# A graph layer on one core: three of eighty gathers by single rows from two queues, byte offsets loaded up to 28 at a time, and the loop's copies of the transposes on VectorE

## The chip, the cores and the metric

The kernel runs on one core of one Trainium2 chip. The metric is the device time of one execution in microseconds, lower is better; the median of several runs is compared.

## The reference

Shapes are 12500 nodes of 64 numbers, 212500 edges sorted by destination, and 64 numbers for each edge, all float32. Cut to what matters:

```python
h = relu(layernorm(x))                                   # per node, 64 wide
msg_in = concatenate([h[src], edge_attr_64], axis=1)     # per edge, 128 wide
msg = relu(msg_in @ W_pre + b_pre)                       # 128x128
z_sum = segment_sum(msg, dst, 12500)
deg = segment_sum(ones, dst, 12500)
z = z_sum / maximum(deg, 1)
out = x + where(deg > 0, relu(z @ W_up + b_up) + h, h)   # 128 -> 64
```

`src` is random, so `h[src]` is a gather of 212500 rows of 256 bytes from a table in device memory.

## The kernel before

The 212500 edges are cut into 415 chunks of 512 edges (J = 4 tiles of 128 partitions) and a tail of 20. The table `h_table` is written first; the first 10 chunks gather raw `x` instead and are normalized on the spot. Ring buffers `comb[0..9]` hold one chunk each: columns 0 to 63 the gathered rows, 64 to 127 the edge numbers.

Each chunk goes through these steps. GpSimd issues one indirect DMA for each tile, four for a chunk (`gather`, L406 to L412), with the offsets in `src_idx`. SyncE loads the chunk's edges (`load_edges`, L244). TensorE transposes the four tiles into a PSUM bank (`turn`, L583). ScalarE copies the bank to `comb_t` in SBUF (`chunk`, L497). TensorE multiplies by `W_pre` (`multiply`, L589), VectorE takes the maximum with the negated bias and writes `msg` (L819), TensorE sums the messages over a window of 64 destinations with a one-hot matrix (`sum_window`, L599) that VectorE made (L812), and VectorE adds the window into `acc` (L829 to L834). Every 5 chunks ScalarE stages 150 finished nodes (`stage`, L502), TensorE projects them (L606, L607), VectorE finishes them (L840 to L852), and SyncE stores them and loads the next `x` and `h` (L310, L301, L302).

TensorE takes the steps in the order turn(n), multiply(n-1), sum_window(n-2), and VectorE in the order one_hot(n), message(n-1), add_window(n-2). Chunks 0 to 14 are written out; the other 400 run in 40 passes of 10 chunks (RING). In 39 of these passes one tile of the ten chunks' forty, tile 3 of the chunk with u = 2, is not gathered by GpSimd but fetched row by row: 64 rows by SyncE and 64 by ScalarE, each row one DMA of 256 bytes (`fetch_rows`, L228 to L233). SyncE loads the 128 node numbers of that tile into `row_idx` (L324). Each queue fetches 8 rows after each of eight chunks (`ROW_AT`), and before each 8 rows it loads 8 node numbers into registers (L229).

What holds the queues together: GpSimd refills a ring buffer when the chunk that had it ten chunks before has been turned; SyncE's edges wait for the same. SyncE loads offsets for 5 chunks (L240) after the gathers that used the buffer have landed (L289). ScalarE fetches the rows of the next pass's tile between its copies. TensorE's turn of the chunk with the row tile waits for all 128 rows. So each of GpSimd, SyncE, ScalarE, and TensorE with VectorE can run several chunks apart from the others, and the slowest per pass sets the pace.

Of the kernel before, what the change touches and what calls it, by code (L numbers as in the profile page):

```python
# [5 lines left out]
def gnn_kernel(nc, x, src, dst, edge, W_pre, b_pre, W_up, b_up, out):  # L6
# [6 lines left out]
    P = 128  # L13
# [20 lines left out]
    BODIES = (STEPS - LAG) // 2  # L34
    assert LAG + 2 * BODIES == STEPS
# [5 lines left out]
    ROW_U = 2  # L41
    ROW_K = U + ROW_U
    ROW_J = J - 1
    ROW_HALF = P // 2
    ROW_AT = range(2, 10)
    ROW_CUTS = [q * ROW_HALF // len(ROW_AT) for q in range(len(ROW_AT) + 1)]
    ROW_DONE = 16 * ROW_HALF // 2
    assert all(sum(ROW_CUTS[q + 1] - ROW_CUTS[q] for q in range(h, len(ROW_AT), 2)) * 16 == ROW_DONE for h in range(2))
    assert ROW_K == (FIRST + ROW_U) % RING and ROW_U <= ROW_AT[0]

# [15 lines left out]
    assert LOOP_FIN * FIN + EXTRA * 2 * NP == N and G_FIN * 2 * NP == N and LOOP_FIN == 2 * BODIES  # L66
# [20 lines left out]
    src_tiles = src[0:TAIL0].rearrange("(c p j) -> c p j", p=P, j=J)  # L87
    src_steps = src[0:TAIL0].rearrange("(i u p j) -> i p u j", i=STEPS, u=U, p=P)
    edge_chunks = edge[0:TAIL0, :].rearrange("(c p j) f -> c p j f", p=P, j=J)
    x_main = x[0:MAIN, :].rearrange("(p k) f -> p k f", k=NK)  # L90

    h_table = nc.dram_tensor("h_table", [N, D], f32)
    h_main = h_table[0:MAIN, :].rearrange("(p k) f -> p k f", k=NK)

    with ExitStack() as ctx:
# [44 lines left out]
        row_idx = sb("row_idx", [1, P], i32)  # L140
# [56 lines left out]
        row_idx_in, row_loads_begun = sem("row_idx_in"), sem("row_loads_begun")  # L197
        act_rows_begun = sem("act_rows_begun")
        rows_by_sp, rows_by_act = ([sem(f"rows_by_{name}{h}") for h in range(2)] for name in ("sp", "act"))
# [38 lines left out]
        def _(sp):  # L238
# [29 lines left out]
            for n in range(2, RAW):  # L268
                load_edges(n, n)
            sp.dma_start(w_up[:, 0:D], W_up).then_inc(weights_in, 16)  # L270
# [25 lines left out]
            load_next_idx(2, 0, 1)  # L296
            for n in range(RAW, FIRST):
                load_next_edges(n, n % RING)
# [19 lines left out]
            def load_row_idx(i):  # L318

                if not isinstance(i, int) or i > 1:  # L320
                    for h in range(2):
                        sp.wait_ge(rows_by_act[h], ROW_DONE * (i - 1))
                    sp.sem_inc(row_loads_begun, 1)
                sp.dma_start(row_idx[:, :].unsqueeze(2), src_tiles[bass.ds(RING * i + (FIRST + ROW_U), 1), :, ROW_J:ROW_J + 1],  # L324
                             allow_slow_non_contiguous=True).then_inc(row_idx_in, 16)

            def load_body_edges(i, u, with_rows=True):
                load_next_edges(RING * i + (FIRST + u), (U + u) % RING)
                if with_rows and u in ROW_AT:
                    q = u - ROW_AT[0]  # L330
                    if q == 0:
                        sp.wait_ge(row_idx_in, 16 * i)
                        sp.sem_inc(row_loads_begun, 1)
                    fetch_rows(sp, mybir.EngineType.SP, ROW_CUTS[q], ROW_CUTS[q + 1], rows_by_sp[q % 2])

            for i in range(2):
                load_next_idx(LAG + 2 * i, 1, i + 1)
                if i > 0:
                    load_row_idx(i)
                for u in range(U):  # L340
                    load_body_edges(i, u, i > 0)
                if i == 0:
                    load_more()
                else:
                    load_part(2 * i - 1, 1)
                load_next_idx(LAG + 2 * i + 1, 0, i + 2)
                for u in range(U, RING):
                    load_body_edges(i, u, i > 0)
                if i == 0:
                    load_part(0, 0)  # L350
                else:
                    store_result(0, 0)
                    load_next_part(2, 0)
            with sp.Fori(2, BODIES) as i:
                load_next_idx(2 * i + LAG, 1, i + 1)
                load_row_idx(i)
                for u in range(U):
                    load_body_edges(i, u)
                store_result(2 * i - 3, 1)
                load_next_part(2 * i - 1, 1)  # L360
                load_next_idx(2 * i + (LAG + 1), 0, i + 2)
                for u in range(U, RING):
                    load_body_edges(i, u)
                store_result(2 * i - 2, 0)
                load_next_part(2 * i, 0)
# [9 lines left out]
            sp.wait_ge(stored[0], 16 * BODIES)  # L375
            sp.wait_ge(stored[1], 16 * BODIES)
# [18 lines left out]
        def _(pool):  # L395
# [27 lines left out]
            def gather_body(i, row_tile):  # L423
                pool.wait_ge(idx_in[1], 16 * i + 32)
                for u in range(U):
                    pool.wait_ge(turned, RING * i + (FIRST + u - (RING - 1)))
                    gather(U + u, h_table, src_idx[1][:, u, :], ROW_J if row_tile and u == ROW_U else J)
                pool.wait_ge(idx_in[0], 16 * i + 48)
                for u in range(U):
                    pool.wait_ge(turned, RING * i + (FIRST + U + u - (RING - 1)))  # L430
                    gather(u, h_table, src_idx[0][:, u, :])
# [27 lines left out]
        def _(act):  # L459
# [54 lines left out]
            act.wait_ge(h_stored, 16 * (len(PIECES) + 1))  # L514

            def body(i, with_rows):
                for u in range(RING):
                    chunk(RING * i + (FIRST + u), FIRST + u)
                    if with_rows and u in ROW_AT:
                        q = u - ROW_AT[0]  # L520
                        if q == 0:
                            act.wait_ge(row_idx_in, 16 * i + 16)
                            act.sem_inc(act_rows_begun, 1)
                        fetch_rows(act, mybir.EngineType.Activation, ROW_HALF + ROW_CUTS[q], ROW_HALF + ROW_CUTS[q + 1],
                                   rows_by_act[q % 2])
                    if u % U == 2:

                        act.wait_ge(added, RING * i + (FIRST + u - 2))
                        act.wait_ge(deg_added, RING * i + (FIRST + u - 2))
                        stage((2 * i + u // U) * FIN, HALF)  # L530
# [465 lines left out]
```

## Time and profile before

| what | value |
|---|---|
| median of 3 runs | 2067.79 us (2066.71 to 2069.07) |
| the profiled execution, its own time | 2070.14 us |
| its span in the trace | 2068.3 us |
| busy: PE / DVE / ACT / POOL | 63% / 46% / 15% / 75% |
| mean granted clock of TensorE over the span | 0.789 |
| GpSimd gathers | 1581 from `h_table`, 40 from `x` |
| row DMAs | 2496 from SyncE, 2496 from ScalarE |

In the profile PE is TensorE, DVE VectorE, ACT ScalarE, POOL GpSimd and SP SyncE; a q behind the name (SPq) is the engine's instruction queue, whose register and DMA-issuing instructions are not counted as busy. So ACT's 15% says nothing of how full its queue is, and SP has no busy time at all: both are read from their instructions' starts.

### The profile page before, as it was taken

The page shows a single profiled execution, that of the slowest core. Times are in us where ns is not written, and L with a number is a line of the kernel's source. Part 1 is how long each engine was busy: PE and PEld are TensorE (multiplying, and loading weights), DVE is VectorE, ACT ScalarE, POOL GpSimd, SP SyncE. Part 2 cuts the span into 40 slices and gives each one's busy share as a digit, 9 for nine tenths or more (in the row PEclk, how much of TensorE's full clock was granted, in tenths as well). Part 3 has the DMA queues.
Part 4 walks back from the last instruction along what each step waited for, and adds up shares of the span by engine and source line. Part 5 has one row for each costly group of instructions (what it writes and reads, how often), then busy time and mean ns, then how long its engine had stood idle before and what let it go on. Part 6 is the DMA issues. An engine that isn't in the chain of part 4 may idle for free.

```text
span 2068.3 us, 48986 instructions
## 1 busy us (share of the span) xinstructions
PE 1302.7 (63%) x8994; PEld 1233.5 (60%) x8994; DVE 961.3 (46%) x2750; ACT 319.7 (15%) x587; POOL 1550.9 (75%) x1630
## 2 busy tenths in 40 slices
PE   1855656666666666666656565666666666666666
PEld 0855556666565666656656555665656566656566
DVE  7834444444444444444445444444444444444444
ACT  6511111111111111111111111111111111111111
POOL 7777777777777777777777777777777777777774
PEclk9977787787878777787777877778787877787877
DMA  6323223332323232222323222223232322223221
GB/s 177 87 52 58 59 57 59 60 62 57 60 57 59 57 59 60 57 59 57 60 57 60 57 59 58 59 60 62 57 59 57 59 58 59 59 57 60 57 59 30
DMA packets 384518, 127.15 MB, mean 61 GB/s; under 512 B 357185, under 2 KB 357451, under 8 KB 384411
## 3 DMA queue, kind: packets, MB, share of 16 engines
q1 hardware_dynamic: 327598, 73.02, 16.7%
q0 software_dynamic: 51904, 53.23, 13.3%
q10 hardware_dynamic: 4992, 0.65, 0.2%
q8 instruction: 8, 0.13, 0.0%
q14 instruction: 16, 0.13, 0.0%
HBM read 120.32 MB, written 6.40 MB: 61 GB/s over the span
## 4 chain that ended last, share of the span: by engine, by line
SPq 67%; issue 21%; POOL 5%; DVE 2%; PE 2%; ACT 1%; DMA 1%; ACTq 1%; POOLq 0%; DVEq 0%
SPq L233 34%; SPq L229 13%; SPq L244 11%; POOL comb L409 5%; SPq L240 2%; SPq L310 2%; SPq L301 2%; SPq L302 1%; SPq L324 1%; ACT nodes L474 1%; DVE stats L707 1%; PE bank L589 1%; SPq L293 1%; ACTq L233 0%; PE bank L599 0%
## 5 line engine op out<-in xcount | busy, mean ns | idle before, releaser
L409 POOL DMA_INDIRECT comb<-h_table,src_idx x1581 | 1509.1, 955 | 483.9 <-issue 475.0
L589 PE MATMUL bank<-w_pre,comb_t 128*128 128x128 f32 x3320 | 571.5, 327 | 282.7 <-ACT comb_t L497 280.2
L819 DVE TENSOR_TENSOR msg<-bank,b_neg 128x512 f32<-128x512 f32 x415 | 286.3, 690 | 979.7 <-PE bank L589 958.9
L589 PEld LDWEIGHTS bank<-w_pre,comb_t 128*128 128x128 f32 x3320 | 512.0, 235 | 332.2 <-ACT comb_t L497 304.7
L599 PE MATMUL bank<-onehot,msg 128*128 128x64 f32 x3320 | 515.9, 310 | 0.6 <-DVE msg L819 0.6
L599 PEld LDWEIGHTS bank<-onehot,msg 128*128 128x128 f32 x3320 | 510.1, 234 | 1.4 <-DVE msg L819 1.3
L583 PE MATMUL bank<-ident,comb 128*128 128x128 f32 x1660 | 313.8, 323 | 305.3 <-DMA comb<-h_table 289.3
L497 ACT ACTIVATE comb_t<-bank 128x512 f32<-128x512 f32 x415 | 242.0, 593 | 1295.7 <-PE bank L583 790.5
L583 PEld LDWEIGHTS bank<-ident,comb 128*128 128x128 f32 x1660 | 242.4, 183 | 311.5 <-issue 302.2
L829 DVE TENSOR_REDUCE deg_win<-onehot 128x64 f32<-128x256 f32 x415 | 244.9, 590 | 49.9 <-issue 10.7
L812 DVE TENSOR_TENSOR onehot<-iota,rel_cols 128x256 f32<-128x256 f32 x415 | 176.4, 425 | 9.0 <-issue 8.8
L606 PE MATMUL bank<-w_up,sums 128*75 128x65 f32 x324 | 58.7, 274 | 151.0 <-ACT sums L502 151.0
L606 PEld LDWEIGHTS bank<-w_up,sums 128*75 128x75 f32 x324 | 41.3, 173 | 162.6 <-ACT sums L502 159.8
L832 DVE TENSOR_TENSOR acc<-acc,bank 128x64 f32 x415 | 88.7, 214 | 25.9 <-PE bank L599 24.2
L502 ACT ACTIVATE sums<-acc 128x300 f32 (+2 forms) x81 | 37.1, 458 | 408.6 <-DVE acc L834 243.2
L834 DVE TENSOR_TENSOR acc<-acc,deg_win 128x64 f32 x415 | 94.2, 227 | 5.1
L607 PE MATMUL bank<-b_last,sums 128*75 128x65 f32 x324 | 55.2, 264 | 0.0
L409 POOL DMA_INDIRECT comb<-in_x_dram,src_idx x40 | 40.0, 999 | 13.9 <-issue 11.9
L607 PEld LDWEIGHTS bank<-b_last,sums 128*75 128x75 f32 x324 | 43.1, 180 | 0.0
L844 DVE SCALAR_TENSOR_TENSOR upd<-bank,deg_inv 75x128 f32<-75x128 f32 (+1 forms) x82 | 23.5, 287 | 2.8
L848 DVE TENSOR_TENSOR res<-upd,xh 75x128 f32<-75x128 f32 x80 | 23.1, 289 | 2.8
L474 ACT ACTIVATE nodes<-nodes,shift,rstd 128x64 f32<-128x64 f32 x68 | 23.0, 425 | 3.3 <-DVE shift L737 3.3
(96 smaller groups left out, 151.5 us busy)
## 6 DMA issues: line engine op xcount, KB each, us to landing
comb<-in_edge_attr_dram SPq DMA_DIRECT2D x415, 128.0 KB
comb<-h_table ACTq DMA_DIRECT2D x2496, 0.2 KB
comb<-h_table SPq DMA_DIRECT2D x2496, 0.2 KB
comb<-h_table,src_idx POOLq DMA_INDIRECT x1581
x_part<-in_x_dram SPq DMA_DIRECT2D x80, 37.5 KB
h_part<-h_table SPq DMA_DIRECT2D x80, 37.5 KB
out_dram<-res SPq DMA_DIRECT2D x80, 37.5 KB
nodes<-in_x_dram SPq DMA_DIRECT2D x3, 768.0 KB, 10.0
```

Of the source, the lines that this page charges most:

```text
L229: nodes_read = nc.values_load_multi_w_load_instructions(row_idx[0:1, first:past], engines=[kind], min_val=0, max_val=N - 1, skip_runtime_b ...
L233: eng.dma_start(comb[ROW_K][p:p + 1, ROW_J, 0:D], h_table[bass.ds(node, 1), :]).then_inc(landed, 16)
L244: sp.dma_start(comb[k][:, :, D:F], edge_chunks[bass.ds(n, 1), :, :, :].rearrange("c p j f -> (c p) j f")).then_inc(edge_in[k], 16)
L409: pool.indirect_dma_start(out=comb[k][:, j, 0:D], out_offset=None, in_=table[:, :], in_offset=bass.IndirectOffsetOnAxis(ap=index[:, j:j + ...
L497: act.activation(comb_t[k % 2][:, :, :], ps_t[k % 2][:, :].rearrange("p (j e) -> p j e", j=J), ACT.Copy).then_inc(evacuated, 1)
L583: last = pe.transpose(ps_t[k % 2][:, j * P:(j + 1) * P], comb[k][:, j, :], ident[:, :])
L589: last = pe.matmul(ps_m[k % 2][:, j * F:(j + 1) * F], comb_t[k % 2][:, j, :], w_pre[:, :], start=True, stop=True)
L599: last = pe.matmul(ps_w[k % 2][:, 0:WIN], msg[k % 2][:, j, :], onehot[k % U][:, j, :], start=(j == 0), stop=(j == J - 1))
L606: pe.matmul(o, sums[:, 0, q, 0:p], w_up[:, :], start=True, stop=False)
L812: dve.tensor_tensor(onehot[k % U][:, :, :], iota[:, 0:WIN].unsqueeze(1).broadcast_to([P, J, WIN]), rel.unsqueeze(2).broadcast_to([P, J, WI ...
L819: dve.tensor_tensor(msg[k % 2][:, :, :], ps_m[k % 2][:, :].rearrange("p (j f) -> p j f", j=J), b_neg[:, :].unsqueeze(1).broadcast_to([P, J ...
L829: dve.tensor_reduce(deg_win[:, :], onehot[k % U][:, :, :].rearrange("p j w -> p w j"), AX.X, ALU.add).then_inc(deg_summed, 1)
```

## The change

A pass now holds 20 chunks (SB = 4 steps of 5, SC = 20), and 20 passes run. In 19 of them three tiles of eighty are fetched by rows, those of the chunks with u = 3, 10 and 17. SyncE fetches 52 rows of each and ScalarE 76, spread in groups of 4 to 16 rows over all chunks. A table of byte offsets is made once: SyncE loads the source numbers of the row tiles, VectorE multiplies them by 256, SyncE stores them as `row_table`; each tile's 128 offsets are then loaded into `row_at`, and a queue loads up to 28 of them into registers with one instruction. A row's DMA takes its register as a byte offset, with no arithmetic ahead. In the loop the copy of the transposed bank to `comb_t` is made by VectorE; ScalarE keeps it for chunks 0 to 14 and for the tail.

```diff
-    ROW_U = 2
-    ROW_HALF = P // 2
-    ROW_AT = range(2, 10)
+    ROW_U = (3, 10, 17)
+    ROW_SP = 52
+    ROW_LOAD = 28
...
+            cuts = [first + 4 * (q * ((past - first) // 4) // (to - u)) for q in range(to - u + 1)]
+                    loaded = end = max(c for c in cuts[q + 1:most + 1] if c - cuts[q] <= ROW_LOAD)
...
-        def fetch_rows(eng, kind, first, past, landed):
-            nodes_read = nc.values_load_multi_w_load_instructions(
-                row_idx[0:1, first:past], engines=[kind], min_val=0, max_val=N - 1,
-            for p, node in zip(range(first, past), nodes_read):
-                eng.dma_start(comb[ROW_K][p:p + 1, ROW_J, 0:D], h_table[bass.ds(node, 1), :]).then_inc(landed, 16)
+        def load_offsets(kind, r, first, past):
+            offsets = nc.values_load_multi_w_load_instructions(
+                row_at[r][0:1, first:past], engines=[kind], min_val=0, max_val=(N - 1) * D * 4,
+        def fetch_rows(eng, offsets, r, first, past, landed):
+            for p in range(first, past):
+                eng.dma_start(comb[slot][p:p + 1, ROW_J, 0:D].bitcast(mybir.dt.uint8),
+                              h_bytes[bass.ds(offsets[p], D * 4)].rearrange("(a b) -> a b", a=1)).then_inc(landed, 16)
...
+            def load_rows_at(i, r):
+                if not isinstance(i, int) or i > 1:
+                    sp.wait_ge(rows_by_sp[r], ROW_BY_SP * (i - 1))
+                    sp.wait_ge(rows_by_act[r], ROW_BY_ACT * (i - 1))
+                sp.dma_start(row_at[r][:, :], row_table[bass.ds(i, 1), r * P:(r + 1) * P]).then_inc(row_at_in[r], 16)
...
+            def body(i):
+                for u in range(SC):
+                    act.wait_ge(turned, SC * i + (FIRST + u + 1))
+                    rows_part(i, u)
...
+            dve.tensor_scalar(row_off[:, :, :], row_src[:, :, ROW_J::J], float(D * 4), None, ALU.mult
+                              ).then_inc(row_off_made, 1)
...
+            def evacuate(n, k):
+                dve.wait_ge(turned, n + 1)
+                dve.wait_ge(multiplied, n - 1)
+                dve.tensor_copy(comb_t[k % 2][:, :, :], ps_t[k % 2][:, :].rearrange("p (j e) -> p j e", j=J)
+                                ).then_inc(evacuated, 1)
...
                     one_hot(n, k)
+                    evacuate(n, k)
                     message(n - 1, k - 1)
```

SyncE's queue in the loop, before: after a chunk's edges (`comb` from `edge`) come the load of 8 node numbers and, for each row, one register instruction (ISA) and one DMA, eight times; the first of these pairs is shown.

```order
L293 REGISTER_ALU
L244 ISA
L244 DMA comb<-in_edge_attr_dram 128x4x64
L332 REGISTER_ALU
L229 TENSOR_LOAD row_idx
L233 ISA
L233 DMA comb<-h_table 1x64
```

The same place after the change, two chunks long:

```order
L367 REGISTER_ALU
L253 TENSOR_LOAD row_at
L261 DMA comb<-h_table 1x256 x4
L323 REGISTER_ALU
L273 ISA
L273 DMA comb<-in_edge_attr_dram 128x4x64
L261 DMA comb<-h_table 1x256 x8
```

The load stands once for several groups of rows, and no register instruction stands between the rows' DMAs.

VectorE in the loop before, one chunk (`onehot` for chunk n, `msg` for n-1, the rest for n-2):

```order
L812 TENSOR_TENSOR onehot<-iota,rel_cols 128x256
L819 TENSOR_TENSOR msg<-bank,b_neg 128x512
L823 ISA
L823 TENSOR_LOAD base_ok
L823 ISA x2
L828 REGISTER_ALU
L829 TENSOR_REDUCE deg_win<-onehot 128x64
```

And after, the same chunk of the pass:

```order
L861 TENSOR_TENSOR onehot<-iota,rel_cols 128x256
L866 REGISTER_ALU
L867 REGISTER_ALU
L868 COPY comb_t<-bank 128x512
L874 TENSOR_TENSOR msg<-bank,b_neg 128x512
L878 ISA
L878 TENSOR_LOAD base_ok
L878 ISA x2
L884 TENSOR_REDUCE deg_win<-onehot 128x64
```

The copy of a whole bank stands between the one-hot matrix and the message; it was ScalarE's L497 before.

## Rows read from the trace of the kernel before

**Rows 1.** The page: the chain's shares by engine, and GpSimd's group (its columns: busy, mean ns, idle before).

```profile
SPq 67%; issue 21%; POOL 5%; DVE 2%; PE 2%; ACT 1%; DMA 1%; ACTq 1%; POOLq 0%; DVEq 0%
...
L409 POOL DMA_INDIRECT comb<-h_table,src_idx x1581 | 1509.1, 955 | 483.9 <-issue 475.0
```

**Rows 2.** Line L409: min/median/max ns, and GpSimd's idle time before it by cause.

```profile
L409 POOL DMA_INDIRECT comb<-h_table,src_idx x1581: 940/944/1235, 57.6 to 2047.7; - x198
...
  issue: 486.8, 1596
  PE bank L583: 7.0, 23
```

**Rows 3.** Timeline of GpSimd (start, us): the first gathers of chunks 185 and 205.

```profile
919.26 0.94 POOL L409 DMA_INDIRECT comb<-h_table,src_idx  x1 [0.30 <-issue]
...
1017.40 0.94 POOL L409 DMA_INDIRECT comb<-h_table,src_idx  x1 [0.30 <-issue]
```

**Rows 4.** Line L324, once per pass, from 900 to 1900 us; then waits of SyncE's queue.

```profile
L324 SPq DMA_DIRECT2D row_idx<-in_src_dram x21: 607/612/617, 901.7 to 1883.9; - x21
```

```profile
SPq L244 <- PE bank L583: 24.6, 11, 5.2
```

**Rows 5.** Line L233, the rows: min/median/max ns of each instruction, both queues.

```profile
L233 ACTq DMA_DIRECT2D comb<-h_table x2496: 213/213/634, 113.7 to 2017.8; - x192
L233 SPq FUSED_REGOPS  x2496: 37/37/51, 114.6 to 2027.7; - x192
L233 SPq MOVE comb<-h_table x2496: 29/29/42, 114.7 to 2027.8; - x192
L233 SPq DMA_DIRECT2D comb<-h_table x2496: 219/225/311, 114.8 to 2027.8; - x192
```

**Rows 6.** Timeline from 1000 to 1050 us: eight rows from the first start to the last end.

```profile
1014.68 3.12 SPq L233 DMA_DIRECT2D comb<-h_table  x8
...
1024.19 3.03 ACTq L233 DMA_DIRECT2D comb<-h_table  x8
```

**Rows 7.** Register loads: eight numbers (L229), and one number (L374, L544).

```profile
L229 ACTq TENSOR_LOAD <-row_idx x312: 710/721/939, 112.8 to 2013.9; - x156
L229 SPq TENSOR_LOAD <-row_idx x312: 702/969/1021, 113.2 to 2023.8; - x156
```

```profile
L374 SPq TENSOR_LOAD <-n_outside x1: 558/558/558, 2065.8 to 2065.8; - x1
```

```profile
L544 ACTq TENSOR_LOAD <-n_outside x1: 467/467/467, 2060.1 to 2060.1; - x1
```

**Rows 8.** The page: TensorE's turn and what ended most of its waits.

```profile
L583 PE MATMUL bank<-ident,comb 128*128 128x128 f32 x1660 | 313.8, 323 | 305.3 <-DMA comb<-h_table 289.3
```

**Rows 9.** Timeline of TensorE: two turns while it catches up; one chunk's three steps earlier.

```profile
2043.14 0.61 PE L583 MATMUL bank<-ident,comb 128*128 128x128 f32 x4
...
2045.31 0.61 PE L583 MATMUL bank<-ident,comb 128*128 128x128 f32 x4
```

```profile
1018.42 1.06 PE L583 MATMUL bank<-ident,comb 128*128 128x128 f32 x4
...
1019.73 2.08 PE L589 MATMUL bank<-w_pre,comb_t 128*128 128x128 f32 x8 [0.25 <-ACT comb_t L497]
...
1021.60 1.81 PE L599 MATMUL bank<-onehot,msg 128*128 128x64 f32 x8
```

**Rows 10.** The page: ScalarE's copy of a transposed bank.

```profile
L497 ACT ACTIVATE comb_t<-bank 128x512 f32<-128x512 f32 x415 | 242.0, 593 | 1295.7 <-PE bank L583 790.5
```

**Rows 11.** Timeline from 864 to 867 us: a one-hot matrix on VectorE and the gather beside it.

```profile
864.91 0.41 DVE L812 TENSOR_TENSOR onehot<-iota,rel_cols 128x256 f32<-128x256 f32 x1
864.92 1.23 POOL L409 DMA_INDIRECT comb<-h_table,src_idx  x1 [0.30 <-issue]
```

**Rows 12.** Timeline of the end: the last tile's gather, and the message after its turn.

```profile
2047.66 0.94 POOL L409 DMA_INDIRECT comb<-h_table,src_idx  x1 [0.30 <-issue]
...
2052.57 0.69 DVE L819 TENSOR_TENSOR msg<-bank,b_neg 128x512 f32<-128x512 f32 x1 [3.59 <-PE bank L589]
```

More of the change, by code:

```diff
@@ L33, in gnn_kernel, with row_parts @@
     FIRST = LAG * U
-    BODIES = (STEPS - LAG) // 2
-    assert LAG + 2 * BODIES == STEPS
+    SB = 4
+    SC = SB * U
+    BODIES = (STEPS - LAG) // SB
+    assert LAG + SB * BODIES == STEPS and SC % RING == 0 and LAG % 2 == 1 and SB % 2 == 0
     MIDDLE = BODIES // 2
     PAIRS = RAW // 2
-    ROW_U = 2
-    ROW_K = U + ROW_U
+    ROW_U = (3, 10, 17)
+    ROW_TILES = len(ROW_U)
     ROW_J = J - 1
-    ROW_HALF = P // 2
-    ROW_AT = range(2, 10)
[L46 to L49, printed above, removed]
+    ROW_SP = 52
+    ROW_LOAD = 28
+    ROW_BY_SP, ROW_BY_ACT = 16 * ROW_SP, 16 * (P - ROW_SP)
+    def row_parts(first, past, ahead):
+        parts = {}
+        for r, (u, to) in enumerate(zip(ROW_U, ROW_U[1:] + (ROW_U[0] + SC,))):
+            cuts = [first + 4 * (q * ((past - first) // 4) // (to - u)) for q in range(to - u + 1)]
+            loaded = first
+            for q in range(to - u):
+                at, end = (u + q - ahead) % SC, None
+                if cuts[q] == loaded:
+                    most = min(to - u, q + SC - at)
+                    loaded = end = max(c for c in cuts[q + 1:most + 1] if c - cuts[q] <= ROW_LOAD)
+                parts[at] = (r, cuts[q], cuts[q + 1], end)
+        return parts
+    SP_PARTS, ACT_PARTS = row_parts(0, ROW_SP, 0), row_parts(ROW_SP, P, RING)
+    assert len(SP_PARTS) == SC and all((U + u) % RING not in (U - 1, RING - 1) for u in ROW_U)
     NK = N // P
@@ L327, in load_body_edges @@
[L327 to L353, printed above, removed]
@@ L366, in _ @@
+            load_body(0)
+            sp.wait_ge(row_table_stored, 16)
+            load_body(1)
+            with sp.Fori(2, BODIES) as i:
+                load_body(i)
+            for u in range(ROW_U[0]):
+                rows_part(BODIES, u)
             load_next_part(LOOP_FIN - 1, 1)
@@ L422, in _, with gather_body @@
                 gather(n % RING, h_table, src_idx[0][:, n % U, :])
[L423 to L431, printed above, removed]
+            def gather_body(i, with_rows):
+                for t in range(SB):
+                    k = (LAG + t) % 2
+                    pool.wait_ge(idx_in[k], 16 * (SB // 2) * i + 16 * ((LAG + t) // 2 + 1))
+                    for u in range(t * U, (t + 1) * U):
+                        pool.wait_ge(turned, SC * i + (FIRST + u - (RING - 1)))
+                        gather((U + u) % RING, h_table, src_idx[k][:, u % U, :], ROW_J if with_rows and u in ROW_U else J)
             gather_body(0, False)
@@ L627, in body @@
             def body(i):
-                for u in range(RING):
-                    n, k = RING * i + (FIRST + u), FIRST + u
-                    turn(n, k % RING, i + (2 if u < U else 3), i if u == ROW_U else 0)
+                for u in range(SC):
+                    n, k = SC * i + (FIRST + u), FIRST + u
+                    uses = SC // RING * i + (k // RING + 1)
+                    rows = [r for r in range(ROW_TILES) if (ROW_U[r] - u) % RING == 0]
+                    if rows and (not isinstance(i, int) or i > 0):
+                        r = rows[0]
+                        tiles = (SC // RING * J - 1) * i + (J * (k // RING + 1) + (0 if u >= ROW_U[r] else 1))
+                        if u == ROW_U[r]:
+                            pe.wait_ge(rows_by_sp[r], ROW_BY_SP * i)
+                            pe.wait_ge(rows_by_act[r], ROW_BY_ACT * i)
+                        turn(n, k % RING, uses, tiles)
+                    else:
+                        turn(n, k % RING, uses)
                     multiply(n - 1, k - 1)
```

141 lines of the change are left out of this document (83 added, 58 removed).

## The prediction

> **What bounds the kernel now.** I read the busy table first, then the waits, and only then the chain, because the chain misleads here. It gives 67% to SyncE's queue [rows 1]: an engine that never waits is a chain all by itself when followed back. GpSimd is the one to test against it. Its 1581 gathers sit 0.30 us apart, and of the idle time in front of them all but 7.0 us is its own issue time [rows 1, 2]. So GpSimd waits for nobody. 78 gathers, two passes of 39, take 1017.40 - 919.26 = 98.1 us [rows 3], 1.258 us each. SyncE's queue is full too: its pass takes (1883.9 - 901.7) / 20 = 49.1 us, also 98.2 us for two, and its edges waited for TensorE only 24.6 us in the whole run [rows 4]. Both run at one pace, side by side. TensorE does wait, 289.3 us in all, for the row tile [rows 8], but it has room: when it has work it turns a chunk every 2045.31 - 2043.14 = 2.2 us [rows 9] against 4.9 us in which GpSimd gathers one. The effect of the change is therefore worked out per 20 chunks and for each queue apart; the largest of these sums sets the new pace.
>
> **GpSimd.** 39 passes x 1 tile were left out before, 19 x 3 = 57 now, so 18 gathers go: 1563 of `h_table` remain. At 1.25 us each (944 + 300 ns, [rows 2, 3]) that is 22.5 us; a pass of 20 chunks falls from 98.1 to 96.9 us.
>
> **SyncE.** Eight rows take 3.12 us to the end of the last issue [rows 6], so a row's stride before is (3.12 - 0.225) / 7 = 0.414 us. It holds 0.037 + 0.029 + 0.225 us of instructions [rows 5] and so three gaps of 0.041. The register instruction goes with one gap: 0.336 us. If only its own 0.037 went, 0.377; if nothing were saved because the DMA's issue paces the row, 0.414. I take 0.336, as all three are issued one after the other on one queue. Rows: 3 x 52 x 0.336 = 52.4 us. Loads: six per pass, three of 24 and three of 28 offsets. Eight numbers cost 0.969 us, one 0.558 [rows 7], 0.059 for each further one; ScalarE's pair 0.721 and 0.467 gives 0.036. For 26: 1.62 to 2.03; proportional to the number, 26 x 0.121 = 3.15. I take 1.8, between the two slopes, and 0.03 of gap: 6 x 1.83 = 11.0 (at the high end 19.1). The rest of its pass before is 49.1 - 64 x 0.414 - 8 x 1.0 = 14.6 us; without the load of the node numbers (0.61 [rows 4] and 0.4 of registers and a wait) 13.6, twice 27.2, less one branch of 0.4, plus three loads of `row_at` at some 0.9 each: 29.5. Sum 52.4 + 11.0 + 29.5 = 92.9 us. Ends: 92 and 101; with rows at 0.414 it is 105.1.
>
> **ScalarE.** It gives up the copy, so its rows no longer delay what TensorE multiplies. Its row stride is (3.03 - 0.213) / 7 = 0.402 [rows 5, 6], less the same 0.078: 0.324; 228 x 0.324 = 73.9 us. Eleven loads of 12 to 28 offsets, 20.7 on average: 0.721 + 12.7 x 0.036 = 1.18, with a gap 1.21 x 11 = 13.3 (if a load costs the same for any number 8.3, if in proportion 20.9). Twenty waits, four stages and a branch, some 0.2 for a chunk: 4.2. Sum 91.4 us, ends 86 and 99.
>
> **TensorE and VectorE.** VectorE gains 20 copies. No copy from PSUM by VectorE of this size is in the trace; ScalarE's takes 0.593 [rows 10], VectorE's own instruction on the same bank shape 0.69 [rows 12]. At 0.65: 46% of 97 us is 45, plus 13, 58 of 97 us. A single chunk then needs 2.2 + 0.65 = 2.9 us, still under 4.8. TensorE can be the slower of the two: with the clock at its lower level its three steps take 1.06 + 2.08 + 1.81 = 4.95 us [rows 9], just over the pace, at the higher one 2.2. The same chunks ran at both levels before (mean granted clock 0.79 of the span) and TensorE kept up with a long wait in each pass [rows 8], so I add nothing. GpSimd may in any case be slowed only when TensorE is ten chunks behind.
>
> **Start and end.** SyncE's store of the table and VectorE's one instruction on 20 partitions come after `h_table` is stored, and no gather waits for either: nothing. At the end the last gather starts at 2047.66 and the message behind its turn at 2052.57, VectorE having been idle for 3.59 us [rows 12]: the copy fits there and costs 0 to 0.7, I take 0.3. The last row tile is now chunk 412 instead of 407. SyncE issues its last 28 rows after the loop in 2 + 28 x 0.336 = 11 us, six chunks ahead of the turn, so it does not show.
>
> **The sum.** Passes: GpSimd 96.9, SyncE 92.9, ScalarE 91.4, VectorE 58. GpSimd stays the bound. The profiled execution took 2070.1 us; minus 22.5, plus 0.3, is 2047.9. It lies 2.3 above the median, so 2045.6 for a median: I say 2046.
>
> **The rivals.**
>
> (A) A row queue becomes the bound. If loads cost in proportion to their numbers, SyncE's pass is 101 us and each of 19 passes is 2.8 us longer than before: 2068 + 53 = 2121, slower. It decides from 98.2 us a pass, that is from (98.2 - 52.4 - 29.5) / 6 = 2.7 us for a load of 26, and between 96.9 and 98.2 it only eats the gain. For it: SyncE has only 4 us to spare in 97, and no load of more than eight numbers is in the trace. Against: one number alone costs 0.56, so most of a load is fixed. The Trainium skill, Runtime: NRT & Kernel Launch, section Instruction fetch mechanics, puts a register load at about 200 ns per register even in bulk; this trace has 0.121 on SyncE and 0.090 on ScalarE. By the page's figure a load of 26 would be 5.2 us and SyncE's pass 113.
>
> (B) VectorE's two-input instructions hold up gathers more often. The one-hot matrix at 864.91 overlaps the start of the gather at 864.92, and that gather takes 1.23 us instead of 0.944 [rows 11, 2]. Over all 1581 the mean is 955 [rows 1], so this costs 1581 x 0.011 = 17 us now, with VectorE's phase against GpSimd's scattered by ScalarE's rows. After the change TensorE and VectorE run in step with the gathers' landing, and a fixed phase can hit or miss every time. If every second chunk is hit for 0.25 us: 200 x 0.25 = 50, 33 more than now, 2079, slower. It decides from 17 + 22 = 39 us of such delay. If none is hit: 2046 - 17 = 2029.
>
> (C) The copy itself holds gathers up. If a gather that starts within the copy's 0.65 us waits for its end, as behind the one-hot matrix, the mean is 0.65 x 0.65 / (2 x 1.25) = 0.17 us for each of 400 copies: 68 us, 2114. Against it: the message instruction reads PSUM too and lasts 0.69 [rows 12]; if it held gathers that way, 415 of them at 0.19 would raise the mean gather by 50 ns, and it is 11 above the median [rows 1, 2]. [...]
>
> (D) The change doesn't do what it says for the rows: the register instruction goes, but the DMA's issue still takes 0.414. Then SyncE's pass is 105.1 and the time 2068 + 19 x 6.9 = 2199. Against it: a DMA's own issue lasts 0.225 [rows 5], the rest of the stride is the other two instructions and the gaps.
>
> **Chances.** GpSimd stays the bound with about the present collisions, 2036 to 2060: 58%. The same without collisions, 2029 to 2036: 7%. A queue or collisions eat part of the gain, 2060 to 2063.6: 5%; nearly all, 2063.7 to 2071.9: 7%. A or D beyond that: 11%; B: 9%; C: 3%. Faster by over 0.2% (about what a measurement of this kernel can tell from no change) is then 0.70, within it 0.07, slower 0.23. The range from 2030 to 2080 leaves out the lowest end of no collisions and the dear ends of A, C and D, under 2 in 10; it takes in B at half the chunks.
>
> **What would show it.** Right: gathers 0.30 us apart with no wait for TensorE, 77 of them in 96 to 97.5 us; SyncE's rows 0.33 apart and its queue waiting at L318 for landed gathers, once for each 5 chunks; loads of 24 to 28 at 1.6 to 2.0 us; L868 near 0.65 us and TensorE's waits at the multiply gone. Wrong: gathers waiting for a turn (then a queue or TensorE is the bound, and rows that arrive late name it); a mean gather above 0.98 us (B, or C if the long ones lie beside L868).

## The result, and the profile after

The kernel after takes 2106.95 us (2105.43 to 2108.32 in 4 runs), the kernel before 2067.26 in the same comparison: a ratio of 1.019, 95% interval 1.0178 to 1.0203. It is slower by 39.7 us, where 2046 was forecast. The profiled execution has a span of 2105.4 us.

First the page of the kernel after: the chain's shares by engine and by line, the queue that carries program code, and the groups of the gathers, the copy and TensorE's last step of a finished block.

```profile
ACTq 66%; issue 20%; POOL 6%; PE 3%; DVE 2%; ACT 1%; DMA 1%; DVEq 0%; POOLq 0%; SPq 0%
ACTq L261 51%; ACTq L253 14%; POOL comb L443 6%; ACT nodes L506 1%; PE bank L625 1%; PE bank L619 1%; DVE stats L753 1%; PE bank L642 0%; ACTq L563 0%; PE bank L635 0%; ACT sums L534 0%; DMA comb<-h_table,src_idx 0%; PE bank L643 0%; ACTq L564 0%; DMA nodes<-in_x_dram 0%
...
q14 instruction: 337, 2.76, 0.4%
...
L443 POOL DMA_INDIRECT comb<-h_table,src_idx x1563 | 1485.3, 950 | 521.7 <-issue 459.3
L868 DVE COPY comb_t<-bank 128x512 f32<-128x512 f32 x400 | 274.1, 685 | 680.5 <-PE bank L619 680.2
...
L642 PE MATMUL bank<-w_up,sums 128*75 128x65 f32 x324 | 76.9, 340 | 619.3 <-ACT sums L534 619.3
```

Two thirds of the chain are now ScalarE's queue: the row fetches (L261) and the loads of offsets (L253). The gathers are 18 fewer, as the change says, and a gather is no longer than it was (950 against 955 ns in [rows 1]), but GpSimd's idle time is up from 483.9 to 521.7 us. TensorE, which waited for landed data before [rows 8], now waits 619.3 us at L642 for ScalarE's staging copy L534.

The waits by engine, of GpSimd and then of SyncE's queue (us in total, times, longest):

```profile
POOL comb L443 <- issue: 471.2, 1540, 0.6
...
POOL comb L443 <- DMA src_idx<-in_src_dram: 39.3, 23, 3.7
...
POOL comb L443 <- PE bank L619: 25.1, 40, 2.8
```

```profile
SPq L319 <- DMA comb<-h_table,src_idx: 83.6, 10, 20.2
SPq L273 <- PE bank L619: 72.9, 41, 5.3
```

GpSimd stands still for 64 us in these two, where it waited 7.0 us before [rows 2]: for indices that SyncE brings late, and for slots that TensorE frees late.

How long a pass is, and what the queue does between two passes, is read from the branch at the end of its loop: ScalarE's is L574, SyncE's L396 (min/median/max ns, first and last start in us).

```profile
L574 ACTq COMPARE_BRANCH  x18: 44/50/50, 294.4 to 2009.5; - x18
```

```profile
L396 SPq COMPARE_BRANCH  x18: 48/54/54, 353.5 to 2056.1; - x18
```

ScalarE: (2009.5 - 294.4) / 17 = 100.9 us a pass; forecast was 91.4 of work in a pass of 96.9. Adding up the pauses ahead of instructions that wait gives 0.2 us a pass: its queue is full, with 100.7 us of work. SyncE: (2056.1 - 353.5) / 17 = 100.15 us, of which 3.0 waiting, so about 97 of work (forecast 92.9). Both are at or over GpSimd's 96.9.

One branch of ScalarE's loop in close view, from 1000 to 1120 us, and one in the kernel before (L532):

```profile
L574 ACTq FUSED_REGOPS  x2: 50/50/50, 1000.6 to 1100.9; - x2
...
L574 ACTq COMPARE_BRANCH  x1: 50/50/50, 1098.3 to 1098.3; - x1
```

```profile
L532 ACTq COMPARE_BRANCH  x1: 45/45/45, 1035.9 to 1035.9; - x1
L532 ACTq FUSED_REGOPS  x1: 50/50/50, 1036.1 to 1036.1; - x1
```

After: the branch starts at 1098.3 and the first instruction of the next pass at 1100.9, 2.6 us in which the queue does nothing and waits for no semaphore. Before: 0.2 us. The queue of instructions moves 337 packets after and moved 16 before, and the packets lie where the pauses are: in all 17 pauses at SyncE's branch and all 17 at ScalarE's one of them is under way. Within a pass there are four or five more pauses of about 0.3 us between two neighbouring rows.

What the queue's own instructions cost, from the lines of the loads and the rows:

```profile
L253 ACTq TENSOR_LOAD <-row_at x209: 942/1461/1940, 162.0 to 2061.5; - x105
L253 SPq TENSOR_LOAD <-row_at x114: 1787/1932/2146, 163.4 to 2056.2; - x114
```

```profile
L261 ACTq DMA_DIRECT2D comb<-h_table x4332: 213/214/707, 163.5 to 2072.3; - x197
L261 SPq DMA_DIRECT2D comb<-h_table x2964: 224/228/556, 165.5 to 2066.9; - x198
```

ScalarE's 11 loads a pass take 1.48 us each in the mean (forecast 1.18), and its rows stand 0.338 us apart in the mean (forecast 0.324). The pass is full by a sum of small things.

### The profile page after: what moved, and what is told of

It is laid out like the page before. It is cut to its first block, busy times and chain, and to the rows that moved or that the text cites. A ratio compares the mean times of both kernels' runs of the same rounds, so it can differ in the third digit from the quotient of the medians.

```text
span 2105.4 us, 48440 instructions
## 1 busy us (share of the span) xinstructions
PE 1263.7 (60%) x8994; PEld 1207.4 (57%) x8994; DVE 1165.7 (55%) x3151; ACT 94.0 (4%) x187; POOL 1527.4 (73%) x1612
## 4 chain that ended last, share of the span: by engine, by line
ACTq 66%; issue 20%; POOL 6%; PE 3%; DVE 2%; ACT 1%; DMA 1%; DVEq 0%; POOLq 0%; SPq 0%
ACTq L261 51%; ACTq L253 14%; POOL comb L443 6%; ACT nodes L506 1%; PE bank L625 1%; PE bank L619 1%; DVE stats L753 1%; PE bank L642 0%; ACTq L563 0%; PE bank L635 0%; ACT sums L534 0%; DMA comb<-h_table,src_idx 0%; PE bank L643 0%; ACTq L564 0%; DMA nodes<-in_x_dram 0%
## 5 line engine op out<-in xcount | busy, mean ns | idle before, releaser
L443 POOL DMA_INDIRECT comb<-h_table,src_idx x1563 | 1485.3, 950 | 521.7 <-issue 459.3
L868 DVE COPY comb_t<-bank 128x512 f32<-128x512 f32 x400 | 274.1, 685 | 680.5 <-PE bank L619 680.2
L625 PE MATMUL bank<-w_pre,comb_t 128*128 128x128 f32 x3320 | 557.3, 322 | 124.0 <-DVE comb_t L868 95.2
L635 PE MATMUL bank<-onehot,msg 128*128 128x64 f32 x3320 | 476.3, 293 | 1.1 <-DVE msg L874 1.1
L635 PEld LDWEIGHTS bank<-onehot,msg 128*128 128x128 f32 x3320 | 471.7, 219 | 1.6 <-DVE msg L874 1.6
L642 PE MATMUL bank<-w_up,sums 128*75 128x65 f32 x324 | 76.9, 340 | 619.3 <-ACT sums L534 619.3
L642 PEld LDWEIGHTS bank<-w_up,sums 128*75 128x75 f32 x324 | 55.8, 232 | 629.8 <-ACT sums L534 627.0
L534 ACT ACTIVATE sums<-acc 128x300 f32 (+2 forms) x81 | 37.1, 458 | 1960.6 <-issue 1804.1
L643 PE MATMUL bank<-b_last,sums 128*75 128x65 f32 x324 | 72.9, 328 | 0.0
L643 PEld LDWEIGHTS bank<-b_last,sums 128*75 128x75 f32 x324 | 59.4, 243 | 0.0
L907 DVE TENSOR_TENSOR xh<-x_part,h_part 75x128 f32<-75x128 f32 x80 | 22.6, 282 | 2.3 <-issue 2.3
```

What stands on the lines that cost most here:

```text
L443: pool.indirect_dma_start(out=comb[k][:, j, 0:D], out_offset=None, in_=table[:, :], in_offset=bass.IndirectOffsetOnAxis(ap=index[:, j:j + ...
L625: last = pe.matmul(ps_m[k % 2][:, j * F:(j + 1) * F], comb_t[k % 2][:, j, :], w_pre[:, :], start=True, stop=True)
L635: last = pe.matmul(ps_w[k % 2][:, 0:WIN], msg[k % 2][:, j, :], onehot[k % U][:, j, :], start=(j == 0), stop=(j == J - 1))
L642: pe.matmul(o, sums[:, 0, q, 0:p], w_up[:, :], start=True, stop=False)
L643: last = pe.matmul(o, sums[:, 1, q, 0:p], b_last[:, :], start=False, stop=True)
L868: dve.tensor_copy(comb_t[k % 2][:, :, :], ps_t[k % 2][:, :].rearrange("p (j e) -> p j e", j=J)).then_inc(evacuated, 1)
```

## The experiments

The theory that I took to the chip: **the queues are full**. ScalarE's work of 100.7 us a pass sets the pace, SyncE's 97 is next, and a part of both is program code fetched anew in every pass, since the loops are twice as long as before. The rivals: **the coupling** (TensorE's wait for the staging copy, which stands behind 8 to 16 rows, is the cost, whatever the queue's load), and **the copy** (VectorE's copy holds up gathers, or lengthens the loop of turn, copy and multiply).

Where a run's queues are told below as pass and work, the pass is the distance of two branches as above, and the work is the pass less the pauses ahead of waiting instructions. ScalarE's 100.7 us stand as 100.8 in some of the expectations.

### Longer loops alone

The kernel before, with every loop's body written twice. For SyncE:

```
-            with sp.Fori(2, BODIES) as i:
+            def sp_body(i):
...
+            with sp.Fori(1, BODIES // 2) as m:
+                sp_body(2 * m)
+                sp_body(2 * m + 1)
```

> The kernel before, with every loop body written twice (so one pass of each loop is 20 chunks, as in the kernel after) and nothing else changed: the same instructions in the same order, only the loops are longer than they were. If longer loops have their code fetched anew in each pass, about 2.6 us at the branch back and some 0.3 us at each further piece of code, as the trace of the kernel after suggests, SyncE's queue, which has no slack (98.2 us of work in 20 chunks), grows by about 3.5 us per pass of 20 chunks, and 19 passes give about 65 us: about 2130 us. If the pauses at the branch of the kernel after have another cause, the time stays at 2067 us.

2120.9 us (2120.2 to 2124.9), ratio 1.0262 (1.0244 to 1.0279): 53 us slower for the same instructions in the same order. The branch of SyncE's loop in it, all of them, and then the one between 1000 and 1120 us:

```profile
L366 SPq COMPARE_BRANCH  x19: 48/54/58, 261.1 to 2083.8; - x19
...
L366 SPq COMPARE_BRANCH  x1: 54/54/54, 1071.4 to 1071.4; - x1
L366 SPq FUSED_REGOPS  x1: 65/65/65, 1074.1 to 1074.1; - x1
```

A pass of 20 chunks takes (2083.8 - 261.1) / 18 = 101.3 us against twice 49.1, without any wait: 3.1 us more, and the pause at the branch is 2.7 us, 2.4 more than one had before. 18 passes of 3.1 us are 56. The instructions' own work did not change, so what a longer loop costs by itself is shown: 3 us a pass. That it is the fetch of code is read from the pause, which waits for no semaphore, and from the instruction queue: 266 packets against 16, with one under way in each of the 18 pauses at SyncE's branch, and none at any branch of that loop in the kernel before. I had said 65, from 3.5 us a pass.

### Two of three tiles by rows

The third tile goes back to GpSimd; nothing else of the change is undone.

```
+    ROW_FETCHED = 2
...
+                if r >= ROW_FETCHED:
+                    return
...
-                ... ROW_J if with_rows and u in ROW_U else J)
+                ... ROW_J if with_rows and u in ROW_U[:ROW_FETCHED] else J)
```

> The kernel after with two of its three tiles of eighty taken by rows; the third is gathered by GpSimd again, as every other tile. Copies on VectorE and the offsets' loads are as in the kernel after. Theory (ScalarE's and SyncE's queues are full in the kernel after): ScalarE's work falls from 100.8 us a pass to about 70, SyncE's to about 75, GpSimd has 78 gathers a pass (98.1 us) and is the bound: about 2068 us. Rivals: if VectorE's copy holds up GpSimd's gathers, or the copy's place in VectorE's order lengthens the loop of turn, copy and multiply, the time stays above 2085 us, since both are still there.

2068.3 us, ratio 1.0 (0.9991 to 1.001), as expected. Its chain and its gathers:

```profile
POOL 62%; issue 22%; PE 4%; DMA 3%; SPq 3%; ACTq 2%; DVE 2%; POOLq 1%; ACT 1%; DVEq 0%
...
L446 POOL DMA_INDIRECT comb<-h_table,src_idx x1582 | 1503.5, 950 | 483.9 <-issue 477.4
```

GpSimd is the bound again, at 97.9 us a pass of 78 gathers; ScalarE works 69 and SyncE 71 of them. So VectorE's copy, which is in this run, costs nothing that shows while GpSimd is the bound.

### Fewer rows, everything else kept

```
+    ROW_OUT = (36, 76)
...
             for p in range(first, past):
-                eng.dma_start(comb[slot][p:p + 1, ...
+                if not ROW_OUT[0] <= p < ROW_OUT[1]:
+                    eng.dma_start(comb[slot][p:p + 1, ...
```

> The kernel after without the fetches of rows 36 to 75 of each of the three tiles (16 of SyncE's 52 rows and 24 of ScalarE's 76 in a tile): 48 and 72 fetches less a pass, so these rows of the tiles keep old content, and the output is not the reference's. All waits, loads of offsets, copies and gathers stay. Theory (full queues): ScalarE's work falls from 100.8 us a pass to about 77, SyncE's from 97.3 to about 80, GpSimd's 77 gathers (96.9 us) bound, and the forecast of 2046 us comes true within 6 us. Rivals: if the copy on VectorE holds up gathers, or the wait for ScalarE's staging copy is what costs apart from the rows' work, most of the 40 us stays: over 2075 us.

2043.7 us (2042.4 to 2045.5), ratio 0.9885 (0.9868 to 0.9901). Chain, gathers, and ScalarE's branch (L576 here):

```profile
POOL 70%; issue 23%; DVE 2%; PE 2%; POOLq 1%; ACT 1%; DMA 1%; DVEq 0%; SPq 0%; ACTq 0%
...
L445 POOL DMA_INDIRECT comb<-h_table,src_idx x1563 | 1488.1, 952 | 478.2 <-issue 473.8
```

```profile
L576 ACTq COMPARE_BRANCH  x18: 44/50/50, 288.1 to 1932.7; - x18
```

A pass is (1932.7 - 288.1) / 17 = 96.7 us where it was forecast at 96.9, and the time is what the forecast said of a kernel that GpSimd bounds. ScalarE's work is 70 us and SyncE's 76. The order of the code, the copy's place and all waits are those of the kernel after. What is gone is work of the two queues, and some more of it than was meant: three of ScalarE's 11 loads a pass went too, and SyncE's loop, now 364 instructions, pauses 0.24 us at its branch in place of 2.6. The copy falls as a rival, since it is still there. The coupling is not decided by this run: fewer rows stand ahead of the staging copies, and TensorE's wait for them (L644 here) fell as well, from 619.3 to 20.2 us. The next run takes it alone. The bill against the kernel after: 17 passes of ScalarE are 1715.1 - 1644.6 = 70.5 us shorter, the first one ends 6.3 us earlier, and 12 of it come back at the end, where the queues no longer matter: 64.8 us of span.

### The staging copy ahead of the rows

```
+                    if u % U == 2:
+                        act.wait_ge(added, ...)
+                        act.wait_ge(deg_added, ...)
+                        stage((SB * i + u // U) * FIN, HALF)
                     rows_part(i, u)
```

> The kernel after with ScalarE's staging copy ahead of the rows of its step instead of behind them; same work. Theory (ScalarE's queue is full, 100.8 us a pass): where the staging copy stands in a full queue moves nothing: 2107 us within 5. Rival (TensorE's 619 us of waits for the staging copy are the cost, because it stands behind 8 to 16 rows, up to 5.5 us): with that wait gone the time falls by 20 us or more.

2098.0 us (2096.9 to 2101.1), ratio 1.0147 (1.013 to 1.0164): 9 us less than the kernel after, more than the 5 that I allowed and less than half of what the rival needs. The page's row of the wait:

```profile
L642 PE MATMUL bank<-w_up,sums 128*75 128x65 f32 x324 | 74.8, 333 | 563.0 <-ACT sums L534 555.2
```

TensorE still waits 555 us for the staging copy, wherever it stands, since ScalarE's pass is still 100.65 us with next to no wait: the wait is what a full queue looks like from TensorE, and not the cause. Of the 9 us, 4 lie in ScalarE's 17 passes (294.6 to 2005.7 here) and some 5 at the end of the run, where the last staging copies come earlier.

### Four rows of each tile to SyncE

```
-    ROW_SP = 52
+    ROW_SP = 56
```

> The kernel after with ROW_SP 56 in place of 52: four rows of each tile, 12 a pass, go from ScalarE's queue to SyncE's. Theory (both row queues are over GpSimd's 96.9 us a pass): ScalarE's work falls from 100.7 us to about 96.7, SyncE's rises from 97.2 us by 12 times 0.357 us to about 101.5, and the time is 2107 to 2120 us: moving rows between the queues wins nothing. Rival (only ScalarE's place between TensorE's turns and the staging copies is the trouble, and SyncE has room): about 2040 to 2060 us.

2131.0 us (2130.3 to 2132.2), ratio 1.0306 (1.0289 to 1.0323). Chain and SyncE's branch:

```profile
SPq 64%; issue 20%; POOL 6%; PE 4%; DVE 2%; DMA 1%; ACT 1%; ACTq 1%; DVEq 0%; POOLq 0%
```

```profile
L396 SPq COMPARE_BRANCH  x18: 48/54/54, 357.3 to 2093.7; - x18
```

The chain moves over to SyncE, at (2093.7 - 357.3) / 17 = 102.1 us a pass, without a wait; ScalarE's work falls to 94. The two queues hold 196 us of work together here and 198 in the kernel after, where twice GpSimd's pace is 194, so moving rows from one to the other does not bring both under it. The sign is as expected. The size is 11 us over the range I gave, and that is SyncE's 0.6 us a pass over my 101.5. My sum had left out its loads: with 56 rows a tile SyncE makes eight of them a pass in place of six, 13.4 us in place of 11.6.

### The copy back on ScalarE

In the run with two tiles by rows, `chunk` on ScalarE makes the copies again and `evacuate` on VectorE goes.

```
-                    act.wait_ge(turned, SC * i + (FIRST + u + 1))
-                    act.sem_inc(act_parts_begun, 1)
+                    chunk(SC * i + (FIRST + u), FIRST + u)
...
-                    evacuate(n, k)
```

> The run with two of three tiles taken by rows (2068 us), and in it the loop's copies of the transposes back on ScalarE, where the kernel before has them. ScalarE's work rises from 69 us a pass by 20 copies of about 0.6 us to some 84 us, under GpSimd's 98. Theory (the copy's engine is free, GpSimd's gathers bound): 2068 us within 5. Rival (the copy on VectorE holds gathers up): 10 us or more faster than 2068.

2067.0 us, ratio 0.9993 (0.9983 to 1.0003), against 1.0 with the copy on VectorE. The copy's engine moves nothing as long as neither is full. That rival falls here a second time. The 84 us of work that I computed for ScalarE are wrong, though: less all pauses ahead of waiting instructions, those ahead of the copies included, it is 73 us, only some 3 more than in the run before this edit. A copy of 0.6 us occupies the engine and not its queue: behind 353 of the 415 copies here, and behind 286 of 415 in the kernel before, the queue's next instruction starts while the copy still runs. Handing the twenty copies of a pass to VectorE has therefore freed about 3 us of ScalarE's queue, not 12.

### A lighter queue: staging on VectorE

The kernel after, with the staging copy taken off ScalarE, and the offsets of two tiles brought by one transfer.

```
-                        stage((SB * i + u // U) * FIN, HALF)
...
+                    if u % U == 2:
+                        ...
+                        dve.tensor_copy(sums[:, :, :, 0:HALF], own).then_inc(staged, 1)
...
+                if r == 1:
+                    sp.dma_start(row_at_pair[:, :], row_table[bass.ds(i, 1), 0:2 * P]).then_inc(row_at_in[0], 16)
```

> The kernel after with two things taken off the full queues: the staging copy of ScalarE (4 a pass, about 4.3 us of the queue with its waits) moves to VectorE, and SyncE brings the offsets of the first two tiles with one transfer in place of two (about 0.8 us). Theory: ScalarE's work goes from 100.7 to about 96.4 us, SyncE's from 97.2 to 96.4, GpSimd's gathers are at 96.9, and the time is 2045 to 2057 us, the forecast of the change. Rival (the cost is elsewhere): 2080 us or more.

2066.0 us, ratio 0.9988 (0.9978 to 0.9997): 41 us better than the kernel after, and yet not the forecast. ScalarE's work fell by 1.9 us, to 98.8, and not by 4.3: four staging copies had cost the queue about half of what I had charged to them. SyncE came to 95.3. The chain is ScalarE's with 44%. Still too full by 2 us. This run removes the coupling as well (TensorE's wait for the staging copies is 3.1 us here). Of the 38 us between the two profiled executions, 29 lie in ScalarE's 17 passes and 8 behind the last of them, as with the staging copy ahead of the rows; these 8 may be the coupling's, the 29 are work.

### Fewer waits on ScalarE

```
-                    act.wait_ge(turned, SC * i + (FIRST + u + 1))
-                    act.sem_inc(act_parts_begun, 1)
+                    if ACT_PARTS[u][1] == ROW_SP or isinstance(i, int):
+                        act.wait_ge(turned, SC * i + (FIRST + u + 1))
+                        act.sem_inc(act_parts_begun, 1)
```

> The run with the staging copy on VectorE (2066 us; ScalarE's work there 98.9 us a pass, still over GpSimd's 96.7), and in it ScalarE waits for TensorE's turn at the first part of each tile alone, 3 times a pass in place of 20. A wait with its arithmetic takes about 0.14 us of the queue, so 17 of them are 2.4 us, and ScalarE's work falls to about 96.5 us. Theory (the queue full in the kernel after): GpSimd bounds at last, about 2043 to 2050 us, 16 us or more under the 2066 before. Rival (something else than the queue's own work holds the pass): 2060 us or more.

2050.0 us (2047.6 to 2051.8), ratio 0.9898 (0.9882 to 0.9915). ScalarE's pass is 97.8 us, still full (1.1 us of work under the run before this one, not 2.4, as its 11 loads a pass, of the same sizes, take 1.58 us each in place of 1.49), and GpSimd's is 97.3, with gathers that are longer than in any other run:

```profile
L448 POOL DMA_INDIRECT comb<-h_table,src_idx x1563 | 1497.2, 958 | 478.3 <-issue 460.5
```

At last the time of the forecast, with the full computation. In two steps, 1.9 us a pass off ScalarE's queue with 1.8 off SyncE's, and then 1.1 off ScalarE's, were worth 41 and 16 us, and no gather was touched. The gathers above 1 us are 116 here and 62 in the run before, and what they have over 0.941 us sums to 21.4 and 11.0 us: the stretching that rival B describes is there, and more of it than in the kernel before (16.5 us).

### One input of two out of SBUF

Two edits, first on top of the staging run and then of the run with fewer waits: the one-hot comparison reads its row of numbers from PSUM, and the sum of a one-hot tile's columns is written there.

```
+        iota_ps, deg_ps = bank[7][:, 256:256 + WIN], bank[7][:, 320:320 + WIN]
...
-                    one_hot(n, k)
+                    one_hot(n, k, iota_ps)
...
-                dve.tensor_tensor(deg, deg, deg_win[:, :], ALU.add).then_inc(deg_added, 1)
+                dve.tensor_tensor(deg, deg, deg_ps, ALU.add).then_inc(deg_added, 1)
```

> The run before this one, and VectorE's comparison that makes the one-hot tile reads its row of numbers from PSUM, and its sum of columns goes to PSUM, so that neither the comparison nor the addition to the degrees has two inputs in SBUF. If two SBUF inputs are what stretches a gather that is under way, the 8 to 11 us of gathers over 1 us shrink to a few, GpSimd's pass falls to about 96.3 us, and the time is 5 to 10 us under that of the run before this one, unless the queues, at 96.4 us, hold it. If not: the same time.

2064.6 us, ratio 0.9985 (0.9975 to 0.9994): no difference to 0.9988, as ScalarE's 98.7 us hold it. The time tells nothing of the gathers, but the trace does: their mean falls from 951 to 945 ns, and those above 1 us from 62 to 19.

> The run before this one with VectorE's row of numbers and sum of columns in PSUM as well. The queues (96.5 and 95.6 us a pass) and GpSimd (96.3 without the stretched gathers) are level. If two inputs in SBUF stretch the gathers, 2036 to 2046 us, up to 8 us under the run before this one.

2042.1 us (2040.5 to 2047.5), ratio 0.9872 (0.985 to 0.9893). This is the fastest kernel of the study, 1.3% under the kernel before and 3% under the one after. Chain and gathers:

```profile
POOL 35%; SPq 32%; issue 21%; PE 4%; DMA 4%; DVE 2%; ACT 1%; POOLq 1%; DVEq 0%; ACTq 0%
...
L449 POOL DMA_INDIRECT comb<-h_table,src_idx x1563 | 1479.9, 947 | 478.7 <-issue 464.8
```

GpSimd and a queue share the chain: they are level. Against the run with fewer waits it is 8 us less in the median, but the two intervals overlap. The clean comparison is on the run with two tiles, where only GpSimd counts:

> The run with two of three tiles taken by rows (2068 us, GpSimd the bound, queues with 27 us of slack), and in it the one-hot comparison reads its row of numbers from PSUM and the sum of columns goes to PSUM, so that two frequent instructions of VectorE have one input in SBUF in place of two. If these are what stretches 54 of the gathers there (8.7 us beyond 941 ns each), the time falls by 5 to 9 us, to about 2060. If VectorE's work of any kind stretches them, it stays at 2068.

2058.5 us, ratio 0.9944 (0.9927 to 0.996) against 1.0 (0.9991 to 1.001) without the edit. The gathers' line without it (L446) and with it (L447), min/median/max ns:

```profile
L446 POOL DMA_INDIRECT comb<-h_table,src_idx x1582: 940/944/1247, 57.4 to 2042.2; - x198
```

```profile
L447 POOL DMA_INDIRECT comb<-h_table,src_idx x1582: 941/946/1146, 57.3 to 2036.2; - x198
```

The gathers' busy time falls from 1503.5 to 1497.2 us, their last start from 2042.2 to 2036.2, and the profiled execution's own time from 2064.9 to 2058.6: the 6 us between these two are gathers that are no longer stretched. The medians differ by 10 us; the other 4 are in no trace, as the profiled execution without the edit was the fastest of its ten.

That it is the instructions with two inputs in SBUF is also read from which of them lie beside a long gather. In the kernel before, 92 of the 100 gathers above 1 us overlap a one-hot comparison (L812, two inputs in SBUF), and 23% of the short ones do; for the message (L819, one input in PSUM) it is 36% and 33%, and for the sum of columns (L829, one input) 11% and 32%. With the edit 10 long gathers are left, 7 of them beside `res` (L909), which still has two inputs in SBUF.

## Why the prediction was wrong, point by point

- **GpSimd's share: right.** 18 gathers fewer, 1.25 us each, 96.9 us a pass. In its passes 2 to 7 of the kernel after, before the backlog of the queues reaches it, GpSimd's pass is 96.5 to 97.3 us; with fewer rows it is 96.7 throughout, and the time 2043.7.
- **ScalarE, the step that failed.** The sum said "91.4 us, ends 86 and 99"; the trace has 100.7, outside the ends. The 9.3 us, from adding up the trace pass by pass: loads 16.6 in place of 13.3 (+3.3); rows 77.1 in place of 73.9 (+3.2, of them about 1.2 the short pauses in the code); the branch 2.7 us longer; the rest 0.1. Of the load's two slopes I took ScalarE's 0.036 us for a further number, from one pair of unlike lines [rows 7]. Measured on ScalarE by size: 8 numbers 0.72, 12 0.96, 20 1.44, 24 1.67, 28 1.90 us, that is 0.0585 for each further one, very nearly the 0.059 that SyncE's pair gave. The one slope that both engines share was in my rows, and I used it on one of them.
- **No term for code.** The prediction has no line for fetching the program, about 4 us a pass on ScalarE (2.7 of them at the branch) and a little less on SyncE (2.4 at the branch). The run with longer loops alone prices it at 53 us for the kernel before. By an estimate, 100.7 less these 4, ScalarE's pass would be GpSimd's 96.9 without it; the run in which it was 97.8 took 2050 us. The traffic of the instruction queue, 16 packets before, was on the page that I read, and the doubling of the loops was in the diff.
- **SyncE.** Forecast 92.9, measured 97.1, within "92 and 101": rows 55.7 in place of 52.4, loads 11.8 in place of 11.0 (1.94 us each, forecast 1.8), the branch 2.4 more, the rest 2.3 less.
- **Rows get cheaper: right** in the kind, from 0.414 us to 0.357 on SyncE and from 0.402 to 0.338 on ScalarE. The numbers before are [rows 6]'s, those after are means over all rows, with what stands between them. I had 0.336 and 0.324, from stretches of eight rows less the register instruction. Left out were the slower issue right behind a load (0.46 us on ScalarE against a median of 0.214) and the pauses in the code. Rival D falls.
- **Rival A was the right mechanism on the wrong queue.** "A row queue becomes the bound", decisive from 98.2 us a pass: yes. But it was worked for SyncE, with loads in proportion to their size, and ScalarE, whose slack of 5.5 us I held for safe and whose price I had not worked out, was the one. The price 2121 was near the 2107 by chance. Its loads are not proportional: 28 numbers cost 2.01 us on SyncE, not 3.4. The Trainium skill, Runtime: NRT & Kernel Launch, section Instruction fetch mechanics, has about 200 ns for a register even in bulk; measured were 0.0585 us for a further one, and 2.01 us for 28 with all, 0.072 each.
- **Rival B** (collisions in step): did not happen. Summed over the gathers above 1 us, the excess over 0.941 was 16.5 us before (100 gathers) and 9.5 after (49). Its mechanism is real all the same, as the runs with PSUM inputs and the 21.4 us of the run with fewer waits show.
- **Rival C** (the copy holds gathers): fell in two runs, and in the mean gather of 950 ns. The copy takes 0.685 us, at the upper bound of 0.59 to 0.69. The Trainium skill, VectorE: DVE Perf Modes, section Why PSUM operands drop a tier, says that any operand in PSUM keeps VectorE out of the mode that takes both SBUF read ports. The traces agree: with this copy, whose source is in PSUM, on VectorE the mean gather is 950 ns, and with it on ScalarE 952.
- **The signs that I named.** "Gathers waiting for a turn" did show, 25.1 us. Of the signs for right, "TensorE's waits at the multiply gone" held in part: they fell from 280.2 to 95.2 us in the loop. The larger sign was one that I had not named: an engine with a branch and no wait between its passes.

## What to carry to other kernels

Work that is taken from the bounding engine and put on queues with "some room" has to be summed with everything that a queue does, in the mean and not by its best stretch. Here 5.5 us of room out of 97 were eaten by three terms of about 3 us each. A loop that is made longer can have a price of its own: look at the distance from the branch to the next pass's first instruction, and at the bytes of the instruction queue, before and after. When a wait of hundreds of microseconds shows up on an engine, ask first whether the engine it waits for ever waits itself; if not, moving the two against each other wins little, and taking any microsecond off the full one wins it in each pass.

## What the runs showed of the hardware that I had not expected

- **Code is fetched in each pass of a long loop, and it is not a matter of length alone.** The pause at a branch is 2.5 to 3.7 us or 0.2 to 0.3, with nothing between. By instructions in a pass of the trace: SyncE 455, 460, 486 and 547 with it, 275, 348 and 364 without; ScalarE 371 to 390 and 478 to 527 with it, 240 without; TensorE's 509 show none. VectorE runs the same body in two loops, the first half of the bodies at one place in the program and the second at another. In the last run above both hold 354 instructions, and only the second one pauses (first the branch of the first loop, then one of the second):

```profile
L955 DVEq COMPARE_BRANCH  x1: 56/56/56, 972.4 to 972.4; - x1
L955 DVEq FUSED_REGOPS  x1: 98/98/98, 972.7 to 972.7; - x1
```

```profile
L980 DVEq COMPARE_BRANCH  x1: 63/63/63, 1460.5 to 1460.5; - x1
L980 DVEq FUSED_REGOPS  x1: 98/98/98, 1463.2 to 1463.2; - x1
```

  0.3 us and 2.7 us for the same code, and at the nine branches of the second loop an instruction packet is under way each time, at those of the first never. In the kernel before with doubled loops it is the other way round: 297 instructions, 3.7 us in the first loop and 0.2 in the second. The Trainium skill, Runtime: NRT & Kernel Launch, section Instruction fetch mechanics, gives most engines room for 512 instructions in two blocks of 256, TensorE four times as much, and a forced fetch when a taken branch leaves the two blocks. By that rule a loop of 257 to 512 pauses or not by how many blocks it touches, so by its start, and all of the counts above agree. No run here moved a loop's start and nothing else.
- **A load of many registers is cheap for each one.** 0.0585 us for each further number on ScalarE between 8 and 28, over some 0.25 us that any load costs (0.72 - 8 x 0.0585).
- **The first row fetch behind a load is slow on ScalarE**, 0.46 us in the mean in place of 0.23 for the others; on SyncE it is 0.28 in place of 0.25.
